# List of tokens per expert slot by one-hot products on TensorE instead of a scatter; raw expert weights loaded one slot up, partly by GpSimd; convolution first

## The edit

- The list: each place is split into a tile number and a row in the tile. For each of 32 (token tile, choice) pairs VectorE writes two one-hot matrices in float16, 128 x 128 by row and 128 x 39 by tile, the latter times the token number, and TensorE adds up the 32 products in PSUM, in four groups of 8, behind the chunks 1 to 4 of the closing stage. The scatter, its DRAM list and the transpose are gone.
- The raw weights: 7 instead of 3 experts have their raw pieces in the place of the next expert's split weights; only the last expert's go through the buffers w32. SyncE issues pieces 0 to 5, in the last row's stage ahead of the closing one; GpSimd issues pieces 6 to 23, each expert behind what frees its place. SyncE's own closing loads no longer have pieces among them, and the stores of the row before come behind the third chunk's load.
- The splits of pieces 0 to 4 stand ahead of the closing stage, and the others are dealt out anew over the chunks. In the last row's stage, pieces 0 and 1 are split on ScalarE ahead of `token_rstd` and on VectorE ahead of `normed`.
- The start: the convolution's two constants are loaded first and have a semaphore of their own, and the copies of the first projection and the convolution come ahead of the waits for the other constants.

The diff, cut to its core:

```diff
@@ -60,10 +60,11 @@
 EPS = 1e-5
+ROUND = 12582912.0
 WS = 64.0
 HC = HS / WS
-EARLY = 3
+EARLY = E - 1
 AT_ONCE = 6
...
@@ -250,6 +251,10 @@
+        GROUP = 8
+        by_row = w32[:, :, 0:GROUP * P // 2].bitcast(F16).rearrange("p g (n r) -> p g n r", n=GROUP)
+        by_tile = w32[:, :, L:L + GROUP * (NT + 1) // 2].bitcast(F16).rearrange("p g (n i) -> p g n i", n=GROUP)
...
@@ -304,10 +309,7 @@
-            if j // 3 < EARLY:
-                engine.wait_ge(early_in[j // 3], 48)
-            else:
-                engine.wait_ge(raw_in[j % 2], 16 * (S_OF[j % 2] + (j - (3 * EARLY + (j - 3 * EARLY) % 2)) // 2 + 1))
+            engine.wait_ge(early_in[j // 3], 32 if 3 * EARLY <= j < PIECES - 1 else 48)
...
@@ -324,8 +326,9 @@
-        beside_chunk = [2, 3, 3, 3, 2, 2, 2, 2, 2, 2, 1]
-        split_by = [sum(beside_chunk[:c + 1]) for c in range(CH)]
+        ahead_pieces = 5
+        beside_chunk = [1, 1, 1, 1, 1, 2, 3, 3, 3, 2, 1]
+        split_by = [ahead_pieces + sum(beside_chunk[:c + 1]) for c in range(CH)]
         assert split_by[-1] == PIECES
...
@@ -406,11 +409,7 @@
                 e, src, cols, at, step, raw = piece(j)
-                sp.dma_start(raw, src).then_inc(early_in[e] if e < EARLY else raw_in[j % 2], 16)
-            def next_piece(j):
-                sp.wait_ge(s["experts_lo"], j - 1)
-                load_piece(j)
+                sp.dma_start(raw, src).then_inc(early_in[j // 3], 16)
...
@@ -424,8 +423,10 @@
             load_ctx(0)
+            sp.dma_start(cw[:], conv_w).then_inc(s["conv_in"], 16)
+            sp.dma_start(cbias[:], conv_b).then_inc(s["conv_in"], 16)
             for dst, src in (
-                 (cw[:], conv_w), (cbias[:], conv_b), (xproj[:], xproj_t), (dtw[:], dt_t),
+                (xproj[:], xproj_t), (dtw[:], dt_t),
                 (dtb[:], dt_b), (amat[:], a_log), (dhalf[:], d_skip), (rout[:], router_t), (ident[:], ident_in),
...
@@ -498,6 +497,8 @@
                     sp.wait_ge(s["prod_ready"], SL * B)
+                    for j in range(2):
+                        load_piece(j)
                 for c in range(4, 7):
...
@@ -505,7 +506,7 @@
                 else:
-                    for j in range(AT_ONCE // 2):
+                    for j in range(2, AT_ONCE):
                         load_piece(j)
...
@@ -516,34 +517,21 @@
                 between(bb)
-            for j in range(AT_ONCE // 2, AT_ONCE):
-                load_piece(j)
             load_down(b, 1)
-            store_base(b - 1)
             store_x16(b)
-                pieces = range(split_by[c - 1] + 2 if c else 0, split_by[c] + 2)
-                pieces = [j for j in pieces if 3 * EARLY + 2 <= j < PIECES]
-                for j in pieces[:1]:
-                    next_piece(j)
-                if c + 2 < CH:
-                    sp.wait_ge(s["down_done"], g + 1)
-                    load_down(b, c + 2)
-                for j in pieces[1:]:
-                    next_piece(j)
                 if c == 0:
-                    sp.wait_ge(s["base_out"], 16 * ET * b)
-                    for j in range(AT_ONCE, 3 * EARLY + 2):
-                        load_piece(j)
+                    store_base(b - 1)
+                elif c + 1 < CH:
+                    sp.wait_ge(s["down_done"], g)
+                    load_down(b, c + 1)
...
@@ -765,6 +753,15 @@
+            def list_group(g):
+                pe.wait_ge(s["hots_ok"], g + 1)
+                for n in range(GROUP):
+                    last = pe.matmul(ps[1][:, 0:NT], by_row[:, g % 2, n, :], by_tile[:, g % 2, n, 0:NT],
+                                     start=(g == 0 and n == 0), stop=(g == 2 * TT // GROUP - 1 and n == GROUP - 1),
+                                     skip_group_check=True)
+                last.then_inc(s["list_ps"], 1)
...
@@ -781,9 +778,8 @@
                     down(b, c)
-                    if c == CH - 4:
-                        pe.wait_ge(s["rows_ok"], 1)
-                        pe.transpose(ps[1][:, 0:NT], rows_f[:], ident[0:NT, 0:NT]).then_inc(s["list_ps"], 1)
+                    if 1 <= c <= 2 * TT // GROUP:
+                        list_group(c - 1)
...
@@ -1029,8 +1026,6 @@
                     act.wait_ge(s["experts_lo"], 3 * e)
-                if e == E - 1:
-                    act.wait_ge(s["base_out"], 16 * ET * (B - 1))
                 act.activation(wall[:, e, at:at + cols], raw, ACT.Copy, scale=WS).then_inc(s["experts_hi"], 1)
...
@@ -1054,13 +1049,13 @@
+            projected(0, range(ET))
             act.wait_ge(s["consts"], NCONST)
             act.wait_ge(s["const_dve"], 4)
-            act.wait_ge(s["const_dve2"], 3)
-            projected(0, range(ET))
             squash_conv(0, range(ET))
+            act.wait_ge(s["const_dve2"], 4)
             skip(0)
...
@@ -1095,8 +1090,12 @@
                     squares(bb)
+                    split_piece(0)
+                    split_piece(1)
                     token_rstd(bb)
                     x_high(bb, range(ET))
+                    split_piece(2)
+                    split_piece(3)
...
@@ -1130,14 +1129,14 @@
-            for t in range(ET):
-                rows_out(B - 1, t)
+            rows_out(B - 1, 0)
             router_exps(B - 1)
+            rows_out(B - 1, 1)
+            rows_out(B - 1, 2)
+            split_piece(4)
+            rows_out(B - 1, 3)
             both(0)
-            act.wait_ge(s["lg_ok"], B)
-            act.wait_ge(s["xl_ok"], ET * B)
             for c in range(CH):
...
@@ -1430,7 +1429,7 @@
                 ve.wait_ge(done, 11)
-                ve.tensor_copy(pos[:], posf[:]).then_inc(done, 1)
+                ve.tensor_scalar(tilef[:], posf[:], 1.0 / P, 0.5 / P - 0.5, ALU.mult, ALU.add).then_inc(done, 1)
...
@@ -1438,6 +1437,24 @@
                 ve.tensor_scalar(tid[:], tidf[:], float(E - 1), None, ALU.min).then_inc(done, 1)
+                ve.tensor_scalar(tilef[:], tilef[:], ROUND, ROUND, ALU.add, ALU.subtract).then_inc(done, 1)
+                ve.wait_ge(done, 16)
+                ve.scalar_tensor_tensor(out=rowf[:], in0=tilef[:], scalar=-float(P), in1=posf[:], op0=ALU.mult,
+                                        op1=ALU.add).then_inc(done, 1)
+                ve.tensor_copy(tokenf[:], token[:]).then_inc(done, 1)
+            def place_tokens(g):
+                ve.wait_ge(s["assigned"], ASSIGN)
+                if g == 0:
+                    ve.wait_ge(s["y_pe"], SL * B)
+                after(ve, s["list_ps"], g - 1)
+                for n in range(GROUP):
+                    t, k = (GROUP * g + n) // 2, n % 2
+                    ve.tensor_scalar(by_row[:, g % 2, n, :], row_id[:], rowf[:, k, t:t + 1], None, ALU.is_equal)
+                    last = ve.tensor_scalar(by_tile[:, g % 2, n, 0:NT], index[:, :, 0], tilef[:, k, t:t + 1],
+                                            tokenf[:, t:t + 1], ALU.is_equal, ALU.mult)
+                last.then_inc(s["hots_ok"], 1)
...
@@ -1490,9 +1507,10 @@
             ve.memset(ones16[:], 1.0).then_inc(s["const_dve"], 1)
-            ve.memset(listed[:], 0).then_inc(s["const_dve"], 1)
             ve.memset(keep[:, :, 0:1], 0.0)
             ve.memset(keep[:, :, 1:TT], 1.0)
+            ve.wait_ge(s["conv_in"], 32)
+            convolution(0)
             ve.wait_ge(s["consts"], NCONST)
...
@@ -1502,11 +1520,12 @@
             ve.wait_ge(s["const_dve2"], 4)
-            convolution(0)
             silu_u(0)
             softplus(0)
+            ve.wait_ge(s["row_ids"], 1)
+            ve.tensor_copy(row_id[:], ps[0][:, 0:P])
             ve.wait_ge(s["dtv_ok"], ET)
...
@@ -1532,6 +1551,9 @@
                 centre(bb)
+                if not ahead:
+                    low_piece(0)
+                    low_piece(1)
                 if ahead:
...
@@ -1573,8 +1595,11 @@
             route_choice(B - 1)
+            low_piece(2)
+            low_piece(3)
             finish(B - 2)
             route_weights(B - 1)
+            low_piece(4)
...
@@ -1588,13 +1613,12 @@
                     chunk(c)
-                if c == NP - 1:
-                    ve.wait_ge(s["listed_in"], 16)
-                    ve.tensor_copy(rows_f[:], rows_i[:]).then_inc(s["rows_ok"], 1)
-                if c == 3:
+                if 1 <= c <= 2 * TT // GROUP:
+                    place_tokens(c - 1)
+                if c == 6:
                     sort_choices()
-                if c == NP:
-                    ve.wait_ge(s["list_ps"], 1)
+                if c == 2 * TT // GROUP + 2:
+                    ve.wait_ge(s["list_ps"], 2 * TT // GROUP)
                     ve.tensor_copy(listed[:], ps[1][:, 0:NT]).then_inc(s["listed_ok"], 1)
...
@@ -1659,6 +1683,27 @@
+            def load_piece(j):
+                e, src, cols, at, step, raw = piece(j)
+                if j == 3 * 2:
+                    pool.wait_ge(s["down_done"], CH * (B - 2) + 8)
+                if j == 3 * 3:
+                    pool.wait_ge(s["down_done"], CH * (B - 1))
+                    pool.wait_ge(s["var_ok"], B)
```

(47 more changed lines are left out.)

## The program it belongs to

```python
def step(state, xs):
    d_t, B_t, C_t, u_t = xs
    dA = jnp.exp(d_t[..., None] * A)
    state = state * dA + (d_t * u_t)[..., None] * B_t[:, None, :]
    y_t = jnp.einsum('ben,bn->be', state, C_t)
    return (state, y_t)
...
    shared = jnp.einsum('ti,hi->th', jax.nn.silu(x @ sh_gate_w.T) * (x @ sh_up_w.T), sh_down_w)
    probs = jax.nn.softmax((x @ router_weight.T).astype(jnp.float32), axis=-1)
    top_v, top_i = jax.lax.top_k(probs, TOP_K)
    top_v = top_v / top_v.sum(axis=-1, keepdims=True)
    combine = (jax.nn.one_hot(top_i, E, dtype=top_v.dtype) * top_v[..., None]).sum(axis=1)
    for e in range(E):
        gu = x @ gate_up_proj[e].T
        gate, up = (gu[:, :I_MOE], gu[:, I_MOE:])
        cur = jax.nn.silu(gate) * up @ down_proj[e].T
        out = out + cur * combine[:, e:e + 1]
    out = out + jax.nn.sigmoid(x @ shared_gate_w.T) * shared
...
x = x + jnp.tanh(g_xattn[0]) * scan_block(ctx_1024, layernorm(x))
x = x + jnp.tanh(g_ffn[0]) * expert_block(layernorm(x))
```

## The kernel as it stood

| | |
|---|---|
| median of 3 runs | 1202.3 us |
| lowest, highest | 1198.43, 1207.03 us |
| the profiled execution's own time | 1204.12 us |
| its span | 1202.3 us |
| mean granted TensorE clock | 0.911 of full speed |
| busy: PE, DVE, ACT, POOL | 1015.1, 821.6, 614.5, 539.4 us |
| DMA | 165.58 MB, mean 138 GB/s |

### Profiler output for the unedited kernel

How to read it: one execution, slowest core, us unless ns; L and a number is a source line. 1 busy time by engine, 2 the same in 40 slices (tenths; PEclk the granted TensorE clock), 3 DMA queues, 4 the chain that set the end, 5 groups by cost and what they waited for, 6 DMA issues and landing times.

```text
span 1202.3 us, 13963 instructions
## 1 busy us (share of the span) xinstructions
PE 1015.1 (84%) x4476; PEld 496.2 (41%) x4477; DVE 821.6 (68%) x1046; ACT 614.5 (51%) x868; POOL 539.4 (45%) x283
## 2 busy tenths in 40 slices
PE   4466567799999999999999999983897999999960
PEld 1121122444443544444444433541344666666630
DVE  5899998889998689998678998263453222222253
ACT  3654435677765568673748764342353433334320
POOL 0366650478871348891157785127101111111255
PEclk8688888599999799999799999996998999999985
DMA  5355531354322454432245341386874222222358
GB/s 176 143 196 197 177 126 58 115 192 131 131 79 64 140 192 141 140 105 79 99 139 174 126 139 54 137 259 104 204 279 155 86 75 84 87 87 79 101 179 279
DMA packets 57710, 165.58 MB, mean 138 GB/s; under 512 B 8803, under 2 KB 9328, under 8 KB 56640
## 3 DMA queue, kind: packets, MB, share of 16 engines
q1 hardware_dynamic: 50928, 146.35, 37.0%
q0 software_dynamic: 6736, 18.66, 5.6%
HBM read 134.28 MB, written 37.00 MB: 142 GB/s over the span
## 4 chain that ended last, share of the span: by engine, by line
PE 61%; DVE 18%; issue 7%; ACT 6%; DMA 5%; POOL 2%; DVEq 0%; POOLq 0%; SPq 0%; ACTq 0%
PE ps_gu L682 12%; PE acc L806 12%; PE acc L623 11%; PE acc L704 8%; PE ps_gu L831 6%; DVE land L1286 5%; DVE land L1275 4%; DVE land L1296 2%; DMA wup<-up_split 2%; DVE land L1200 2%; PE ps L644 2%; DVE w L1296 2%; PE ps_gu L592 2%; POOL land L1705 2%; PE ps L794 1%
## 5 line engine op out<-in xcount | busy, mean ns | idle before, releaser
L1648 POOL TENSOR_TENSOR land<-land 128x1024 f32<-128x1024 f32 x124 | 372.2, 3008 | 215.0 <-DVE land L1260 100.9
L682 PE MATMUL ps_gu<-xh,wup 128*128 128x512 f16 x704 | 221.2, 384 | 39.3 <-DMA wup<-up_split 23.3
L1286 DVE TENSOR_TENSOR_SCAN land<-ps,land 128x512 f32<-128x512 f32 x192 | 223.4, 1203 | 0.4
L623 PE MATMUL acc<-w,ident 128*128 128x512 f32 x384 | 186.5, 609 | 8.6 <-DVE w L1296 8.6
L971 ACT ACTIVATE ps<-land,amat 128x512 f32<-128x512 f32 x192 | 129.7, 688 | 109.0 <-DVE land L1286 108.6
L806 PE MATMUL acc<-land,wup 128*128 x936 | 154.7, 316 | 0.0
L1690 POOL DMA_INDIRECT xst<-x_dram,listed x39 | 37.5, 962 | 241.2 <-PE ps L794 209.9
L682 PE MATMUL ps_gu<-xl,wup 128*128 128x512 f16 x352 | 135.1, 384 | 0.0
L1296 DVE TENSOR_TENSOR w<-land 128x1024 f32<-128x1024 f32 x96 | 129.5, 1349 | 5.9 <-PE acc L623 4.4
L623 PE MATMUL acc<-land,ident 128*128 128x512 f32 x128 | 81.3, 775 | 59.3 <-DVE land L1296 59.3
L682 PEld LDWEIGHTS ps_gu<-xh,wup 128*128 128x128 f16 x704 | 69.5, 99 | 147.2 <-issue 50.4
(11 more groups left out here) (189 smaller groups left out, 1528.9 us busy)
## 6 DMA issues: line engine op xcount, KB each, us to landing
land<-bc_dram SPq DMA_DIRECT2D x32, 1024.0 KB, 5.7
wup<-up_split SPq DMA_DIRECT2D x44, 512.0 KB, 3.5
y_dram<-wdown SPq DMA_DIRECT2D x39, 256.0 KB, 2.0
w<-w_raw SPq DMA_DIRECT2D x11, 768.0 KB, 5.4
wdown<-down_split SPq DMA_DIRECT2D x32, 256.0 KB, 2.8
w<-x_up SPq DMA_DIRECT2D x10, 704.0 KB, 4.9
y_dram<-w_raw SPq DMA_DIRECT2D x24, 256.0 KB, 3.8
up_split<-wup SPq DMA_DIRECT2D x11, 512.0 KB, 2.6
```

Of the source, the lines that this page charges most:

```text
L623: last = pe.matmul(acc[:, e, :], ident[:], slots[:, e % 2, n, :], start=False, stop=(n == 1 and u >= SL - ET), skip_group_check=True)
L682: last = pe.matmul(bank[:], wup[:, slot, at:at + P], rhs[:, k, :], start=(n == 0), stop=(n == UPS // 2 - 1), skip_group_check=True)
L1286: ve.tensor_tensor_scan(st[:, e % 2, n, :], ps[n], dbu[:, e % 2, n, :], 0.0, ALU.mult, ALU.add).then_inc(s["scan_n"], 1)
L1648: pool.tensor_tensor(dbu[:, e % 2, :, :], du[:, e:e + 1, :].broadcast_to([P, 2, L]), bc[:, t % 2, 0:2, :], ALU.mult).then_inc(s["dbu_ready ...
```

## On the chip

New time over old: 0.9869, so faster.

The changed kernel took 1185.76 us in the median of 4 runs (1184.97 to 1187.59), the kernel before, run beside it 4 times, 1203.88 us: a ratio of 0.9869 with a 95% interval of 0.9831 to 0.9908. The forecast was 1176 us, with a range of 1164 to 1190. The profiled execution has a span of 1183.0 us and a mean granted clock of 0.918.

The account below looks back on a forecast made before the run. TensorE sets the end and starves in the closing stage, held by raw pieces queued ahead of a chunk's load and the scatter's tiny writes. 1202.3 - 24 - 4 + 3 = 1177, rounded to 1176 us; 8 in 10 between 1164 and 1190.

Parts of the forecast that it names:

- The closing stage: From 788.4 us to the experts' first products: 126.2 us, 38.9 of it waits, would become 102, a gain of 24.
- chunks: In the closing stage: 11 chunks of 5.34 us up and 2.60 down, only 87.3 us, stay.
- shortages: In the closing stage: an estimated 5 us, because twelve pieces are let go almost together as the stage opens.
- the step to the experts: Between the last chunk and the experts: about 6 us stay, the last piece still being loaded late.
- the list products: In the closing stage: 32 small products that make the list, an estimated 4 us.
- The forecast's way to a slower kernel: GpSimd's outstanding large loads delay every chunk's loads 3 to 4 us; norm waits 8 us longer for pieces; about 1206 us.
- The last row's stage: Splits of pieces 0 and 1, ahead of the norm, wait for the first expert's three pieces: a loss of 3 us.
- The start: Convolution begins near 9 us instead of 13.09, no longer behind ScalarE's wait for all constants: a gain of 4 us.
- the clock: Whole kernel: the sum of 1177 us rounded down a little, to 1176, for fewer clock drops.

## Looking back

### Why the prediction was right in its sign and 10 us off

Here the closing stage runs from the first up products of the last row's shared expert to the experts' first products, and the last row's stage from the first down products behind the last scan to the closing stage.

**What made the kernel faster.** The kernel became 18.1 us faster in the medians. The main cause is the removal of the scatter. In the kernel before, 32 indirect DMAs wrote 4-byte token numbers to DRAM during the closing stage. With these alone taken out (the list then stays zero), the kernel took 1183.21 us where the kernel before took 1203.85 beside it, and the closing stage 106.1 us instead of 126.2: 20.1 of the 29.3 us that the whole change took off this stage. The writes had only 2.1% of the DMA engines' time themselves, but each packet of the other queue took 0.36 us beside them and 0.16 without, so that full DMA engines moved 132 to 191 GB/s instead of 379 to 421. The Trainium skill, "DMA: Bandwidth & Descriptors", Specifications, says that transfers under 512 bytes make the DMA engine read, modify and write. The slow packets here agree with small writes being dear, but no run here shows the read-modify-write itself, nor whether it is what slows the others' packets.

**The closing stage (102 us forecast, 96.9 measured).** The prediction took two causes together, raw pieces queued ahead of the chunk's load and the scatter's writes, and removed both. The second is the one that counts: without the scatter, and with the five pieces left ahead of the chunk's load, TensorE's wait for that load fell from 21.1 to 5.1 us. With the scatter kept and the five pieces put behind that load, ahead of the next chunk's, the kernel took 1205.58 us and the closing stage 129.8: the wait moved on one chunk. What taking all pieces out of SyncE's closing loads would bring beside the scatter was not tried. The other 9.2 us (106.1 less 96.9) come with the rest of the change. Without the scatter alone the chain still goes four times through a raw piece loaded late, and after the change not once, which makes the earlier pieces the likely source; no run took them by themselves. In the sum, chunks were right (87.3 forecast, 11 x 7.77 = 85.5), shortages too (5 forecast; 3.9 us of wait and 1.9 of slow products behind it), the step to the experts nearly (6 forecast, 4.6), and the list products were put too high: 4 us forecast, four groups of 0.20 us measured. The forecast's way to a slower kernel, in which GpSimd's loads hold back every chunk by 3 to 4 us, came true for one chunk only, with 3.9 us.

**The last row's stage (+3 us forecast, +17.3 measured).** This is the step that failed. The mechanism was named rightly, the splits of pieces 0 and 1 ahead of the norm wait for the third piece of the first expert, but its price was put far too low, and a second wait was not seen.

- The third piece was issued at 750.7 and landed at 755.0; the two splits took ScalarE to 757.6, and only then came the 1.28 us table load of the logarithm, which before was done beside the wait for the variance. The router started 26.2 us into the stage instead of 22.6. That is 3.6 us, near the 3 of the forecast.
- TensorE stood for 3.6 us ahead of the router, and behind that its granted clock was 0.50: the router took 6.99 us instead of 3.47, the 24 down products behind it 6.96 instead of 5.18, the transposes between 1.80 instead of 0.94. That is 6.2 us more for the same work, which the forecast left out. Not all of it can be put down to the wait. In three traces with no wait at this place, one of them of the kernel before without its scatter, the clock fell to 0.50 there too, and the same products took 3.3 us more than in the kernel before; in three others, among them the kernel before, it did not fall. Why it falls in some and not in others stays open.
- GpSimd let go 2.2 MB of raw pieces at 781.2 us, 3 us ahead of a 256 KB load of down weights, which then took 8.1 us. TensorE waited 4.7 us for it, and 12 products behind it took 5.30 us instead of 2.59. These 7.4 us the forecast did not have at all: it had looked for the harm of early pieces in the closing stage only.

3.6, 6.2 and 7.4 make 17.2 of the 17.3 us; since 3.3 of them can come without a wait, the two waits account for 14 to 17. With the two splits put behind the norm the stage took 48.0 us, and the kernel 1175.63: the splits' place costs 10 us of the median, about what separates the forecast from the result. With the splits left in place and only their third piece loaded early the kernel took 1178.91 us, so most of it is the wait for the load, not the work; the intervals of this run and of the kernel after overlap a little. Letting GpSimd's pieces go two chunks later shortened the stage by 7.6 us and left the time at 1185.28: the closing stage became 4.0 us longer, and the other 3.6 did not show in the median; and on top of the moved splits it gained nothing (1176.12 against 1175.63).

**The table load.** The Trainium skill, "ScalarE: Activation LUTs", What ACT_TABLE_LOAD costs, gives about 1,283 ns for the load and about 1,380 more for a drain. The trace agrees with the first, 1.28 us, and not with the second: the split ended at 757.64, the load began at 757.66, and the logarithm at 758.96.

**The start (-4 us forecast, -2.0 in the trace).** The convolution began 2.9 us earlier, not 4, as the first copy came at 9.50: TensorE's first float32 products, four for the first tile, took 3.8 us at the start, where the forecast had taken some 1.7. That was misread ahead of the result: in the kernel before, 8 of them took 6.25 us, so four take about 3.1. Behind it part was given back. In the five traces with the new start the first scan began at 47.14, 47.77, 48.11, 49.06 and 49.42 us, and in three with the old one at 49.04, 49.12 and 49.30. The projection of x took 5.22 to 5.46 us with the old start and 5.38 to 6.51 with the new one. On average the new start is worth 0.9 us. That it is TensorE's clock that takes the rest is read from the length of the same products, and was not tested by itself; nor was the new start run alone.

**Sum.** Forecast: -24 in the closing stage, -4 at the start, +3 in the last row, and about -1 for the clock. Measured in the traces: -29.3, -2.0, +17.3, with -3.7 from a stretch in the third row where the clock differed without a known cause and -1.6 behind the closing stage. The 14 us missing in the last row's stage were partly made up by the closing stage, which gained 5 us more than was forecast.

### What to carry to other kernels

A scatter of 4-byte elements to DRAM should be priced by what runs beside it: compare GB/s at a full DMA share with and without it. An element-by-element list can come from one-hot products, at 0.2 us of TensorE and 3.1 us of VectorE for each group of eight here, spread over chunks in which VectorE has room.

Work that fills a gap on one engine is free only if its own input is there when the gap opens: look at when the last of its loads is issued, and what that issue waits for. A wait of TensorE can cost more than its own length: in the changed kernel waits of 4.7 and 3.9 us were followed by 2.7 and 1.9 us of slower products, though in two of its variants waits of 3.0 and 3.5 us were followed by only 0.2. Before such a loss is put down to a wait, look whether traces without the wait have it too. And loads let go early took their time from a small load that was due; letting them go later moved the wait to the next load that was due.

### What the runs showed of the hardware

- Beside the scatter's 4-byte writes another queue's packets were slower: 892 packets of the scatter's queue with 0.02 MB, at 2.1% of the engines' time, went with packets of the other queue at 0.36 us instead of 0.16. GpSimd's queue with large loads did no such harm: at 64.7% of the engines' time, in the closing stage after the change, the engines moved 400 GB/s.
- The speed of the same products varies between traces without any change to them: with no gap ahead of them, the router's products took 3.47 us in the kernel before and in the one that loads five pieces a chunk later, and 4.37 to 4.53 us in three others (the kernel before without its scatter; the changed kernel with its third piece early; the changed kernel with the splits behind the norm and GpSimd's pieces later). In these three the granted clock fell to 0.50 behind the router's start with TensorE at work without a gap.
- In the third row's stage the same part of the program ran at a granted clock of 0.79 in one trace and 0.89 in another, which moved everything behind them by 3.6 us; it may be a part of the spread of 8.6 us among the first runs of the kernel before, but that is not shown.
